# Softmax sums and scaling per group of two tiles on VectorE, and two score copies on ScalarE, in a slot-attention kernel

## What was changed

ScalarE's exponentials no longer use the accumulator, and give one signal for a group instead of one for a tile. VectorE sums, inverts and scales a whole group with three instructions, and TensorE waits for the group. The score copies of groups 2 and 3 go from VectorE to ScalarE, placed ahead of the exponentials of groups 1 and 2; a new semaphore tells ScalarE that the inverse RMS is there.

```diff
@@ ScalarE, softmax_and_gates(turn)
-                for g in range(GROUPS):
+                def copy_scores(g):
+
+                    act.wait_ge(s_rows_ready, turn * GROUPS + (g + 1))
+                    act.wait_ge(scores_ready, turn * GROUPS + (g - 1))
+                    act.activation(s_copy[:, g % 2, :], s_rows(g), ACT.Copy, scale=rrms[:, 0:1])\
+                       .then_inc(s_copied_act, 1)
+
+                def exponentials(g):
                     act.wait_ge(max_ready, turn * GROUPS + (g + 1))
                     for t in range(g * GT, (g + 1) * GT):
                         for b in range(B):
                             last = act.activation(attn[:, t, b, :], s_turned(g)[:, t - g * GT, b, :], ACT.Exp,
-                                                  bias=neg_max[:, t, b:b + 1], accum_out=den[:, t, b:b + 1])
-                        last.then_inc(exp_ready, 1)
+                                                  bias=neg_max[:, t, b:b + 1])
+                    last.then_inc(exp_ready, 1)
+
+                exponentials(0)
+                act.wait_ge(rrms_ready, turn + 1)
+                copy_scores(2)
+                exponentials(1)
+                copy_scores(3)
+                exponentials(2)
+                exponentials(3)
@@ TensorE, score, turn_scores, update
-                        pe.wait_ge(s_copied, turn * GROUPS + (g - 1))
+                        pe.wait_ge(s_copied, turn * 2 + (g - 1))
...
-                    pe.wait_ge(s_copied, turn * GROUPS + (g + 1))
+                    pe.wait_ge(s_copied if g < 2 else s_copied_act, turn * 2 + (g % 2 + 1))
...
+                    pe.wait_ge(attn_ready, turn * GROUPS + (g + 1))
                     for t in range(g * GT, (g + 1) * GT):
-                        pe.wait_ge(attn_ready, turn * MT + (t + 1))
@@ VectorE
                 def normalise(g):
-                    for t in range(g * GT, (g + 1) * GT):
-                        dve.wait_ge(exp_ready, turn * MT + (t + 1))
-                        step(dve.reciprocal(den[:, t, :], den[:, t, :]))
-                        dve.tensor_tensor(attn[:, t, :, :], attn[:, t, :, :],
-                                          den[:, t, :].unsqueeze(2).to_broadcast([P, B, K]), ALU.mult)\
-                           .then_inc(attn_ready, 1)
+                    dve.wait_ge(exp_ready, turn * GROUPS + (g + 1))
+                    step(dve.tensor_reduce(group(den, g), group(attn, g), AX_X, ALU.add))
+                    step(dve.reciprocal(group(den, g), group(den, g)))
+                    dve.tensor_tensor(group(attn, g), group(attn, g),
+                                      group(den, g).unsqueeze(3).to_broadcast([P, GT, B, K]), ALU.mult)\
+                       .then_inc(attn_ready, 1)
...
                 copy_scores(0)
                 copy_scores(1)
                 maximum(0)
-                copy_scores(2)
                 maximum(1)
                 normalise(0)
                 maximum(2)
-                copy_scores(3)
                 normalise(1)
                 maximum(3)
                 normalise(2)
                 normalise(3)
```

More of the change, by code:

```diff
@@ L207, in perceiver_layer @@
         rms_ready = sem("rms_ready")
+        rrms_ready = sem("rrms_ready")
         q_raw = sem("q_raw")
@@ L212, in perceiver_layer @@
         s_rows_ready = sem("s_rows_ready")
-        s_copied = sem("s_copied")
+        s_copied, s_copied_act = sem("s_copied"), sem("s_copied_act")
         scores_ready = sem("scores_ready")
@@ L779, in _ @@
                 dve.wait_ge(rms_ready, turn + 1)
-                step(dve.reciprocal(rrms[:, :], rms[:, :]))
+                dve.reciprocal(rrms[:, :], rms[:, :]).then_inc(rrms_ready, 1)
+                dve.wait_ge(rrms_ready, turn + 1)
                 def maximum(g):
@@ L788, in normalise @@
                 def normalise(g):
-                    for t in range(g * GT, (g + 1) * GT):
-                        dve.wait_ge(exp_ready, turn * MT + (t + 1))
-                        step(dve.reciprocal(den[:, t, :], den[:, t, :]))
-                        dve.tensor_tensor(attn[:, t, :, :], attn[:, t, :, :],
-                                          den[:, t, :].unsqueeze(2).to_broadcast([P, B, K]), ALU.mult)\
-                           .then_inc(attn_ready, 1)
+                    dve.wait_ge(exp_ready, turn * GROUPS + (g + 1))
[4 more added lines that the diff above has]
+                       .then_inc(attn_ready, 1)
                 def copy_scores(g):
                     dve.wait_ge(s_rows_ready, turn * GROUPS + (g + 1))
-                    if g >= 2:
-                        dve.wait_ge(scores_ready, turn * GROUPS + (g - 1))
                     dve.tensor_scalar(s_copy[:, g % 2, :], s_rows(g), rrms[:, 0:1], None, ALU.mult)\
@@ L931, in _ @@
                                      op0=ALU.mult, op1=ALU.add).then_inc(fin_ready, 1)
-STEPS_PER_TURN = 16
+STEPS_PER_TURN = 15
 def kernel(**inputs):
```

## The program it belongs to

```python
Pn = rmsnorm(P, input_norm_w)
k_proj = Pn @ Wk.T
v_proj = Pn @ Wv.T
for _ in range(3):
    sn = rmsnorm(slots, slot_norm_w)
    q_proj = sn @ Wq.T
    scores = jnp.einsum('bkd,bmd->bkm', q_proj, k_proj) * SCALE
    attn = jax.nn.softmax(scores, axis=-2)                       # over the 64 slots
    attn = attn / (jnp.sum(attn, axis=-1, keepdims=True) + EPS)
    updates = jnp.einsum('bkm,bmd->bkd', attn, v_proj)
    slots = gru_cell(updates, slots, ...)
```

## Baseline

| what | value |
|---|---|
| measured, median of 3 runs | 155.98 us |
| the profiled execution, span | 152.0 us |
| TensorE matmuls busy | 128.9 us (85%) |
| ScalarE busy | 75.1 us (49%) |
| VectorE busy | 62.4 us (41%) |
| chain that ended last: TensorE, VectorE, ScalarE | 75%, 8%, 7% |
| accumulator reads of the exponentials (line 406) | 48 of 203 ns, 9.7 us |
| exponentials (line 406) | 48 of 312 ns, 14.4 us |
| mean granted TensorE clock, share of full | 0.959 |

### One profiled run, no edit

The page is one execution under the profiler, slowest core; times in us unless marked ns, Lnnn a source line. Parts: engine busy times, 40 slices in busy tenths (PEclk is TensorE's granted clock), DMA queues, the critical chain, the costliest instruction groups (busy, mean ns, idle before and its releaser), DMA issues.

```text
span 152.0 us, 2574 instructions
## 1 busy us (share of the span) xinstructions
PE 128.9 (85%) x877; PEld 103.3 (68%) x877; DVE 62.4 (41%) x224; ACT 75.1 (49%) x235; POOL 2.1 (1%) x16
## 2 busy tenths in 40 slices
PE   0468999999699996999922599999999999999980
PEld 0336677449564595555911299799999999999960
DVE  1356856764848738486484452210100101010114
ACT  0368664841749325583386664334434434434450
POOL 5000000000000000000000000000000000000000
PEclk9999999999999999999997559999999999999997
DMA  4899999999999960000000000000000000000000
GB/s 122 249 405 379 436 422 435 433 420 418 422 440 440 418 272 4 0 0 0 0 0 0 4 0 0 0 0 4 0 2 0 0 4 0 0 0 0 4 0 35
DMA packets 4441, 21.93 MB, mean 144 GB/s; under 512 B 457, under 2 KB 2769, under 8 KB 3409
## 3 DMA queue, kind: packets, MB, share of 16 engines
q1 hardware_dynamic: 4432, 21.82, 35.8%
HBM read 21.69 MB, written 0.13 MB: 144 GB/s over the span
## 4 chain that ended last, share of the span: by engine, by line
PE 75%; DVE 8%; ACT 7%; DMA 5%; issue 2%; SPq 1%; DVEq 0%; ACTq 0%
PE scores_ps L655 20%; PE gates_ps L665 18%; PE bank L560 8%; PE scores_ps L543 8%; DMA ctx_n<-in_ctx 5%; PE gates_ps L508 4%; PE scores_ps L551 3%; PE gates_ps L591 3%; PE bank L517 2%; ACT ctx_n L367 2%; PE bank L591 2%; PE bank L508 2%; ACT nn L420 1%; DVE ctx_t L722 1%; DVE st L696 1%
## 5 line engine op out<-in xcount | busy, mean ns | idle before, releaser
L655 PEld LDWEIGHTS scores_ps<-ctx_t,w1w 128*128 128x128 f32 x256 | 39.5, 199 | 3.4 <-issue 0.3
L655 PE MATMUL scores_ps<-ctx_t,w1w 128*128 128x128 f32 x256 | 40.0, 283 | 0.0
L445 ACT ACTIVATE ctx_t<-scores_ps,colv 128x128 f32<-128x128 f32 x64 | 23.4, 367 | 32.1 <-PE scores_ps L655 32.1
L665 PE MATMUL gates_ps<-w1w,ctx_t 128*128 128x256 f32 x128 | 37.7, 380 | 0.0
L921 DVE SCALAR_TENSOR_TENSOR ctx_t<-gates_ps,ctx_t 128x256 f32<-128x256 f32 x8 | 3.9, 484 | 45.7 <-PE gates_ps L665 45.7
L665 PEld LDWEIGHTS gates_ps<-w1w,ctx_t 128*128 128x128 f32 x128 | 19.6, 191 | 0.2
L406 ACT ACTIVATE attn<-scores_ps,neg_max 128x64 f32<-128x64 f32 x48 | 14.4, 312 | 5.6 <-DVE neg_max L785 5.2
L560 PE MATMUL bank<-ctx_n,attn 128*64 128x257 f32 x96 | 13.2, 396 | 0.0
L543 PE MATMUL scores_ps<-ctx_t,aw 128*64 128x256 f32 x96 | 12.3, 388 | 0.0
L406 ACT ACTIVATION_READ_ACCUMULATOR attn<-scores_ps,neg_max 128x1 f32 x48 | 9.7, 203 | 0.0
L560 PEld LDWEIGHTS bank<-ctx_n,attn 128*64 128x64 f32 x96 | 5.2, 135 | 5.0 <-DVE attn L792 4.5
(11 more groups left out here) (144 smaller groups left out, 154.8 us busy)
## 6 DMA issues: line engine op xcount, KB each, us to landing
w1w<-in_expert_w SPq DMA_DIRECT2D x8, 2048.0 KB, 29.8
ctx_n<-in_ctx SPq DMA_DIRECT2D x4, 512.0 KB, 8.3
gw<-in_gru_w SPq DMA_DIRECT2D x2, 768.0 KB, 10.0
aw<-in_attn_w SPq DMA_DIRECT2D x1, 512.0 KB, 3.9
rowv<-in_rows SPq DMA_DIRECT2D x1, 260.0 KB, 8.7
aw<-in_attn_w SPq DMA_DIRECT2D x1, 256.0 KB, 7.2
xs<-in_x SPq DMA_DIRECT2D x1, 128.0 KB, 2.1
out<-ctx_t SPq DMA_DIRECT2D x1, 128.0 KB, 1.7
```

The source lines that it names most:

```text
L445: act.activation(h_t[:, n % 4, :], bank[n % 4][:, 0:T], ACT.Gelu, bias=colv[:, B1 + n:B1 + n + 1]).then_inc(gelu_done, 1)
L655: last = pe.matmul(bank[n % 4][:, 0:T], w1w2[:, e, c * FF + f * P:c * FF + (f + 1) * P], xf_t[:, c, :], start=(c == 0), stop=(c == C - 1))
L665: last = pe.matmul(bank[4 + e % 2][:, 0:D], h_t[:, n % 4, :], w1w2[:, e, o:o + D], start=(f == 0), stop=(f == FC - 1))
```

## On the chip

Change in run time: +2.1%.

The changed kernel took 158.73 us (median of 4 runs, 157.73 to 159.49) against 155.9 us for the kernel before (median of 4, 154.37 to 156.0): 1.0206 times the time, 95% interval 1.0146 to 1.0266. Some executions of every kernel are slower than the rest; each ratio here compares the fast ones alone and is not the quotient of the two medians. The prediction had 158.2 us, range 156.3 to 159.6.

The account below looks back on a forecast made before the run. TensorE was taken to bound the stage. Head 0.2 and tail 0.53 us made 0.73 us a turn, 2.2 us in three turns, so 155.98 + 2.2 = 158.2 us, range 156.3 to 159.6.

Parts of the forecast that it names:

- the relieved engines were not what TensorE waited for: Softmax: taking accumulator reads and two of four score copies out ends no wait of TensorE; no time gained.
- The head: Start of the update: attention group 0 arrives at 47.75 instead of before 47.62, so update 0 slips by 0.2 us.
- The tail: Last maximum to end of update: two group scalings of 1.0 us, then eight records; 3.1 us, 0.53 more a turn.
- the exponentials of group 3 hide behind the scaling of group 2: After the last maximum: ScalarE's group 3 exponentials run during VectorE's first 1.0 us scaling, adding no time.
- The rival: Softmax and update: TensorE's stream stays the limit, winning at best 0.2 us a turn, 155.3 us; 0.26 for within 1%.
- The sum, 2.2 us: Whole loop: 0.73 us a turn makes 2.2 us in three turns, as nothing after the update can absorb it.

## Afterwards

### Why the prediction was right, with one term mis-sized

The main cause of the 2.8 us that the change costs (155.9 to 158.73 us) is that TensorE now gets the last attention tiles of each turn later. Before, exponentials, scaling and update of single tiles overlapped; now the last group goes through them as a whole, with a sum on VectorE between, and the update that ends the turn starts behind it. Three turns lost 2.99 us in the traces. Grouping by itself, with ScalarE's sums kept, cost 0.58 of the 0.89 us a turn; moving the sums to VectorE cost the other 0.31; the score copies cost nothing in such a turn.

**That the relieved engines were not what TensorE waited for** was right. With only the two score copies moved to ScalarE, scores to update took 9.89 us a turn against 9.88, and with the copies put back on VectorE 10.79 against 10.77. The accumulator reads did cost ScalarE time, four exponentials needing about 1.3 us with them and 0.93 without; but the sum of 0.41 us on VectorE spends what that saves. Taking the reads away alone was not tried; that TensorE did not wait for them is read from the update before the change, whose last three groups ran as one unbroken piece of 3.02 us.

**The head, 0.2 us a turn because attention group 0 comes after TensorE is ready for it,** was right in the second and third turns: by the timelines the update began 5.23 us after the first scores instead of 5.02. It comes from moving the sums: with grouping alone the head did not move. The sum behind the forecast was loose, though: in the trace before the change the maximum of group 1 ended at 46.72 us, and 1.0 us of scaling behind it gives 47.72, not the 47.75 written, which is 0.1 us past the old start at 47.62; the 0.2 needs in addition the step to TensorE, which the forecast priced only at the tail. With groups 2 and 3 handled by tile again, exactly this 0.20 us a turn was left. The first turn lost 0.3 us more there: one product began 0.36 us late behind its reciprocal. Neither the kernel with the copies back on VectorE nor the one with the last two groups by tile, which keeps the copies on ScalarE, shows that wait. What held it is open.

**The tail, 0.53 us a turn,** is the mis-sized term: it measured 0.67 (3.24 us from the last maximum to the end of the update, against 2.57). I priced the sum at 0.35 us, below a maximum of the same size out of PSUM; it took 0.41, hardly less than the maximum's 0.42. The reciprocal of four columns took 0.18 instead of 0.15, so a group needed 1.08 to 1.10 us and not 1.0, and eight update records took 1.09 and not 1.0. The forecast also followed one path only, both scalings and then eight records; the other, the scaling of group 2 and then the sixteen records of both groups, is as long, since in the second turn of the changed kernel TensorE finished with group 2 at 53.50 and the attention of group 3 was there at 53.45. The Trainium skill's page VectorE: DVE Perf Modes, section The TRN2 errata, has two formulas that bear on this. For a float32 tensor_tensor add it has (N + 151) cycles at 0.96 GHz, which for 256 elements makes an estimate of 0.424 us, and the trace agrees with 0.425 for the product here. Its table row for SBUF operands, 58 cycles and one per element, which the section itself calls too low for single operations, would put the sum at an estimated 0.33 us, and there the measured 0.41 decides.

**That the exponentials of group 3 hide behind the scaling of group 2** held, but only by 0.04 us: they ended at 52.32, that scaling at 52.36. The path through ScalarE is as long, so by these rows starting the scaling of group 2 earlier could not by itself end the turn sooner. That was not tried.

**The rival, that TensorE's own stream stays the limit,** fell: the matmuls of the update waited four times, 1.9 us in all, for VectorE's attention, and not once before. Its time was written as 155.3 us; 0.2 us a turn off 155.98 gives 155.4.

**The sum, 2.2 us,** was 2.99 in the loop of the traces and 2.83 in the medians. Of the 0.79 us by which the loop exceeds it, the tail's price is 0.42 in three turns and the first turn's extra 0.31.

The Trainium skill's page Perfetto Trace Analysis, section Optimizing Scalar/DVE Operations, has the rule for both sides: larger operations can help an engine that is saturated, while engines that are not saturated but leave bubbles on another may gain from smaller instructions. The traces agree: VectorE was busy for 6.59 of the 9.90 us of this stage before the change, and halving its reciprocals and products by grouping alone made the stage 0.58 us longer.

### What to carry to other kernels

Before batching small instructions of a helper engine, look at what the bottleneck engine takes from it last: there latency counts and not throughput, and batches lengthen the end of every turn by the part of the work that used to overlap. Where batching pays, keep the last groups fine; here, with the last two of four groups handled by tile and summed on ScalarE again, 0.69 of the 0.89 us a turn came back. Price the drain as a chain, from the last input to the last output, and check the paths through the other engines too, as they can tie.

### What the runs showed of the hardware

Taking 3.2 us of instructions (16 accumulator reads of 203 ns) out of a turn shortened a row of four exponentials only from about 1.3 to 0.93 us, since a read overlaps the exponential ahead of it: from start to start an exponential took 0.29 us with its read and about 0.2 without. The first exponential and its read in the last group of the second turn, before the change:

```profile
49.96 0.31 ACT L406 ACTIVATE attn<-scores_ps,neg_max 128x64 f32<-128x64 f32 x1 [0.56 <-DVE neg_max L785]
...
50.17 0.19 ACT L406 ACTIVATION_READ_ACCUMULATOR attn<-scores_ps,neg_max 128x1 f32 x1
...
50.27 0.30 ACT L406 ACTIVATE attn<-scores_ps,neg_max 128x64 f32<-128x64 f32 x1
```

The same code behind the loop differed by up to 1.3 us between executions, whatever the softmax did, and the granted clock differed with it. It took 74.75 us before the change and 75.55 with it, 76.07 with only the copies moved, whose loop is unchanged, 76.05 with grouping alone, 75.69 with the copies put back and 74.73 with the last two groups by tile. The granted clock was 1.00 in the last 6 us of the loop in all six; then TensorE was busy for only 0.71 of the next 2.4 us, and the clock fell to the lower level, sooner or later: in the windows 2.4 to 5 us behind the loop the mean was 0.87, 0.50, 0.69, 0.66, 0.50 and 0.85, in this order. The rise differed as well, with 0.86, 0.56, 0.50, 0.50, 0.51 and 0.89 between 14 and 16 us behind the loop. A difference of one microsecond between two single spans of this kernel is therefore no evidence; the same stretch within the loop, at full clock, is.
